# Scores that wait for five copied pairs, products mixed by chunk of keys, and copies between two norms' statistics and their use

**Profile.** How to read it: one execution, slowest core, us unless ns; L and a number is a source line. 1 busy time by engine, 2 the same in 40 slices (tenths; PEclk the granted TensorE clock), 3 DMA queues, 4 the chain that set the end, 5 groups by cost and what they waited for, 6 DMA issues and landing times.

```text
span 1383.2 us, 26632 instructions
## 1 busy us (share of the span) xinstructions
PE 1275.2 (92%) x8320; PEld 839.2 (61%) x8321; DVE 1035.3 (75%) x2246; ACT 888.9 (64%) x1434; POOL 223.7 (16%) x265
## 2 busy tenths in 40 slices
PE   5899999999999999999999789999999999999990
PEld 5668668687686686776866544555555555555540
DVE  5675877876877778768766668878787878787875
ACT  3577777676777766867777346666666666666650
POOL 1001003021030030210200321212121212121102
PEclk9999999999999999999999899999999999999995
DMA  9437245264262451643614992863636365611104
GB/s 363 153 112 246 85 173 193 65 245 140 105 250 84 160 204 65 230 141 114 247 70 163 355 357 63 303 232 94 232 94 232 94 230 195 204 23 23 23 9 129
DMA packets 71107, 224.77 MB, mean 163 GB/s; under 512 B 5718, under 2 KB 5956, under 8 KB 64916
## 3 DMA queue, kind: packets, MB, share of 16 engines
q1 hardware_dynamic: 64704, 210.03, 41.4%
q0 software_dynamic: 6336, 14.24, 5.0%
q10 hardware_dynamic: 28, 0.01, 0.0%
HBM read 177.78 MB, written 46.48 MB: 162 GB/s over the span
## 4 chain that ended last, share of the span: by engine, by line
PE 78%; DVE 9%; ACT 5%; issue 4%; DMA 1%; POOL 1%; DVEq 0%; ACTq 0%; POOLq 0%
PE bank L1678 9%; PE bank L1636 8%; PE bank L748 6%; PE bank L749 6%; PE bank L750 6%; PE bank L728 6%; PE bank L729 6%; PE bank L730 6%; PE bank L1599 4%; PE bank L1704 4%; PE bank L1620 3%; PE bank L738 3%; PE bank L1726 2%; PE bank L1645 2%; PE bank L1660 2%
## 5 line engine op out<-in xcount | busy, mean ns | idle before, releaser
L1636 PE MATMUL bank<-moe_w 128*128 128x257 f32 x768 | 189.8, 384 | 6.5 <-DVE moe_w L1023 6.5
L1636 PEld LDWEIGHTS bank<-moe_w 128*128 128x128 f32 x768 | 138.2, 192 | 25.7 <-DVE moe_w L1023 5.8
L728 PE MATMUL bank<-moe_w,arena 128*128 (+1 forms) x368 | 139.5, 379 | 0.7 <-DVE arena L591 0.7
L729 PE MATMUL bank<-moe_w,arena 128*128 (+1 forms) x368 | 139.5, 379 | 0.0
L730 PE MATMUL bank<-moe_w,arena 128*128 (+1 forms) x368 | 139.5, 379 | 0.0
L1678 PE MATMUL bank<-moe_w 128*128 128x512 f16 x384 | 114.4, 379 | 10.0 <-ACT moe_w L1080 7.0
L476 ACT ACTIVATE wosT<-moe_w,now_v_act 128x1024 f16 (+1 forms) x92 | 100.7, 1142 | 27.1 <-PE bank L750 27.1
L1066 ACT ACTIVATE moe_w<-bank,cols,ugain 128x512 f32<-128x512 f32 x96 | 74.6, 777 | 61.6 <-PE bank L1679 60.7
L546 DVE SCALAR_TENSOR_TENSOR arena<-bank,now_b,arena 128x512 f32<-128x512 f32 x92 | 69.0, 750 | 52.2 <-PE bank L730 48.1
L1285 DVE TENSOR_TENSOR moe_w<-bank,moe_w 128x512 f16<-128x512 f32 (+1 forms) x96 | 65.4, 689 | 48.3 <-ACT moe_w L1080 46.1
L421 POOL DMA_INDIRECT acc_rows<-arena,job_idx x23 | 36.7, 1597 | 393.7 <-DVE arena L623 393.7
(11 more groups left out here) (270 smaller groups left out, 3067.7 us busy)
## 6 DMA issues: line engine op xcount, KB each, us to landing
moe_w<-in_L_ffn_w_dram SPq DMA_DIRECT2D x46, 1024.0 KB, 6.2
moe_w<-w_halves SPq DMA_DIRECT2D x8, 4096.0 KB
moe_w<-in_L_ffn_w_dram SPq DMA_DIRECT2D x8, 4096.0 KB
w_halves<-moe_w SPq DMA_DIRECT2D x48, 512.0 KB, 3.7
arena<-in_ctx_dram SPq DMA_DIRECT2D x32, 384.0 KB
arena<-in_L_ffn_w_dram SPq DMA_DIRECT2D x10, 1024.0 KB, 4.9
blocks<-in_L_ffn_w_dram SPq DMA_DIRECT2D x8, 1024.0 KB, 4.8
arena<-in_L_ffn_b_dram SPq DMA_DIRECT2D x8, 1024.0 KB
```

What stands on the lines that cost most here:

```text
L728: nc.tensor.matmul(bank[fb % 2][:, :], xT_low[:, k, :], high, start=(k == 0), stop=False)
L729: nc.tensor.matmul(bank[fb % 2][:, :], xT_high[:, k, :], high, start=False, stop=False)
L1636: last = nc.tensor.matmul(bank[h][:, 0:KEYS], qkT[:, c, b, h * P:(h + 1) * P], cnT[:, b % 2, c, :], start=(c == 0), stop=(c == KC - 1))
```

**Old kernel.**

| what | before |
|---|---|
| time, median of 3 runs | 1384.32 us (1384.16 to 1385.14) |
| span of the profiled execution | 1383.2 us |
| TensorE matmul busy | 1275.2 us (92%) |
| VectorE busy | 1035.3 us (75%) |
| ScalarE busy | 888.9 us (64%) |
| GpSimd busy | 223.7 us (16%) |

**Computes.**

```python
x = x + _L0_xattn_ref(_layernorm(x), ctx_768, ...)   # norms of x and context, 16 heads of 64, Wo
x = x + _L0_attn_ref(_layernorm(x), W_qkv, W_o)      # 16 heads of 32, softmax(qkv @ qkv.T)
x = x + _L0_ffn_ref(_layernorm(x), gate_w, ...)      # top 2 of 8, 512 -> 2048 -> 512, layer norm
```

**Patch.** The first scores of a group wait for one copied pair less, and the third scores wait for all. `av` goes chunk by chunk through the keys, each with its own wait on the high part, where it waited for all three first. The layer norm is cut in two functions, statistics and use; between the two of the second `xn` norm stand the row scales and the residual add, and between the two of `y2` stands the copy of the first half of the heads' output. In the expert stage the lower bound of one tile, so far for the first expert alone, is taken for all eight.

```diff
@@ moe_dve
-            link(nc.vector.tensor_scalar(tiles[:, 0:1], tiles[:, 0:1], 1.0, None, ALU.max))
+            link(nc.vector.tensor_scalar(tiles[:, :], tiles[:, :], 1.0, None, ALU.max))
@@ layernorm
-            def layernorm(n, src, dst, done):
+            def ln_stats(n, src):
 
                 link = chain(dve, ln_step, 2 * n)
                 carry_wait()
@@ -1220,8 +1220,14 @@
                 carry_wait()
                 link(nc.vector.bn_aggr(mv[:, :], stats[:, :]))
                 nc.vector.tensor_scalar(mv[:, 1:2], mv[:, 1:2], EPS, None, ALU.add).then_inc(ln_var, 1)
+
+            def ln_apply(n, src, dst, done):
                 dve.wait_ge(ln_rstd, n + 1)
                 nc.vector.tensor_scalar(dst, src, mv[:, 0:1], rstd[:, 0:1], ALU.subtract, ALU.mult).then_inc(done, 1)
+
+            def layernorm(n, src, dst, done):
+                ln_stats(n, src)
+                ln_apply(n, src, dst, done)
 
             def xn_norm(n, g, second):
 
@@ -1419,20 +1425,26 @@
                 if nxt:
                     cn_stats(g, 6)
                     cn_apply(g, 6)
+                if nxt:
+                    dve.wait_ge(xn_done, 2 * (g + 1) + 1)
+                    ln_stats(ln + 1, xn)
                 if do_a:
                     row_scales(g, 0, 2)
-                if nxt:
-                    xn_norm(ln + 1, g + 1, 1)
-                    ln = ln + 2
                 if do_b:
                     dve.wait_ge(b_full, B_FILLS * (g - 1) + WS_AT + 1)
                     nc.vector.tensor_tensor(x_prev, x_prev, BK[:, :], ALU.add).then_inc(b_free, 1)
+                if nxt:
+                    ln_apply(ln + 1, xn, xn, xn_done)
+                    ln = ln + 2
+                if do_b:
                     dve.wait_ge(b_free, 1 + B_FILLS * (g - 1) + WS_AT + 1)
                     dve.wait_ge(y2_free, g)
-                    layernorm(ln, x_prev, y2[:, :], y_done)
-                    ln = ln + 1
+                    ln_stats(ln, x_prev)
                 if do_a:
                     m_copy(g, O_AT, oT[:, 0:4, :].rearrange("p m t -> p (m t)"), M[0][:, :])
+                if do_b:
+                    ln_apply(ln, x_prev, y2[:, :], y_done)
+                    ln = ln + 1
                 if do_b and not do_a:
                     scales_of()
                 if do_b:
@@ -1629,9 +1641,9 @@
                     at_least(pe, tp_free, (TP_FIRST + TP_FILLS * g) if b == 0 else tp(g, ("ct", b, 2)) + 1)
                 if b > 0:
                     pe.wait_ge(exp_done, HG * (bt - 1) + h + 1)
-                elif h == 0:
+                elif h in (0, 2):
                     for par in range(2):
-                        pe.wait_ge(qk_out[par], QK_PAIRS * (g + 1))
+                        pe.wait_ge(qk_out[par], QK_PAIRS * (g + 1) - (1 if h == 0 else 0))
                 for c in range(KC):
                     last = nc.tensor.matmul(bank[h][:, 0:KEYS], qkT[:, c, b, h * P:(h + 1) * P], cnT[:, b % 2, c, :],
                                             start=(c == 0), stop=(c == KC - 1))
@@ -1664,21 +1676,24 @@
 
                 at, n = ut_at(b, c), GB * g + b
                 ps = m_open(g, at)
+                columns = slice(c * P, (c + 1) * P)
+                for k in range(2):
+                    if c == 0:
+                        pe.wait_ge(p_high_done, 3 * n + k + 1)
+                    nc.tensor.matmul(ps[:, :], n_high[:, b % 2, k, columns], pT_high[:, k, :], start=(k == 0), stop=False)
+                    if c == 0 and k == 0:
+                        pe.wait_ge(n_low_done, n + 1)
+                    nc.tensor.matmul(ps[:, :], n_low[:, b, k, columns], pT_high[:, k, :], start=False, stop=False)
                 if c == 0:
-                    pe.wait_ge(p_high_done, 3 * (n + 1))
-                    pe.wait_ge(n_low_done, n + 1)
-                for i, (n_part, p_part) in enumerate(((n_high[:, b % 2], pT_high), (n_low[:, b], pT_high), (n_high[:, b % 2], pT_low))):
-                    if c == 0 and i == 2:
-                        m_ready(g, UT_AT + 4 * b)
-                        if b < GB - 1:
-                            pe.wait_ge(tp_free, tp(g, ("pt", b, 2)) + 1)
-                        else:
-                            pe.wait_ge(pt3_out, 2 * (g + 1))
-                    for k in range(2):
-                        nc.tensor.matmul(ps[:, :], n_part[:, k, c * P:(c + 1) * P], p_part[:, k, :], start=(k == 0 and i == 0), stop=False)
-                last = nc.tensor.matmul(ps[:, :], n_high[0:PART[2], b % 2, 2, c * P:(c + 1) * P], pT_high[0:PART[2], 2, :],
-                                        start=False, stop=True)
-                last.then_inc(m_full, 1)
+                    m_ready(g, UT_AT + 4 * b)
+                    if b < GB - 1:
+                        pe.wait_ge(tp_free, tp(g, ("pt", b, 2)) + 1)
+                    else:
+                        pe.wait_ge(pt3_out, 2 * (g + 1))
+                for k in range(2):
+                    nc.tensor.matmul(ps[:, :], n_high[:, b % 2, k, columns], pT_low[:, k, :], start=False, stop=False)
+                nc.tensor.matmul(ps[:, :], n_high[0:PART[2], b % 2, 2, columns], pT_high[0:PART[2], 2, :],
+                                 start=False, stop=True).then_inc(m_full, 1)
 
             def o_proj(g, i):
                 ps = m_open(g, O_AT + i)
```

**After the run.** Run time stayed within half a per cent, down by 0.49%.

The changed kernel takes 1378.41 us, the median of 5 runs (1376.47 to 1379.40), where the kernel before takes 1384.16 us (1384.15 to 1385.14) beside it: 5.75 us less, a ratio of 0.9951 with a 95% interval of 0.9939 to 0.9962. The ratio is not that of the two medians, which would be 0.9958; it puts the saving at 6.8 us, between 5.3 and 8.4 us. Either way that is about half of the 11.9 us forecast. The median lies 0.4 us above the range's upper end, 1378 us; the ratio applied to the 1384.32 us on which the forecast rests gives 1377.5 us, just inside. The profiled execution has a span of 1377.8 us, against 1383.2 us.

The account below looks back on a forecast made before the run. TensorE was taken to set the time in the attention stage, with short waits at known places. The terms 6.4 + 5.2 + 0.3 = 11.9 us off 1384.3 gave 1372.4 us, range 1367.5 to 1378.

Parts of the forecast that it names:

- The first scores: Attention stage, all eight groups: TensorE's 6.5 us wait for the last copied pair disappears; 6.4 us counted.
- The products by chunks of keys: Last batch of a group: TensorE's 1.17 us idle time moves behind the first four products; 0 to 1 us in all.
- The norms' order: Second norm's output: rows about 1.1 us earlier, ahead of TensorE, which waited 5.4 us in six groups; 5.2 us counted.
- The rival that was named: Row scales behind statistics hold ScalarE up, delaying next copied pairs some 2 us in eight groups; about 1388 us, slower 0.04.

**Why the prediction was half right.**

- **The first scores.** The prediction took the wait for the last copied pair, 6.5 us over eight groups, as won but for 0.1 us, since nothing behind it was nearer. That was right in mechanism and size: with this edit alone the kernel took 1378.54 us against 1384.97 us, 6.4 us less, an inner group took 91.72 us against 92.59 us, and no other wait of TensorE grew in its inner groups.
- **The products by chunks of keys.** It said that the idle time would move from in front of the first product to in front of the low ones, for 0 to 1 us in all. In the group read, 1.17 us ahead of the first product became 0.21 us there and 0.95 us ahead of the low products. VectorE's three subtractions, 2.01 us, decide in either order, so hardly any gain is to be seen. No run tried this order alone.
- **The norms' order.** It said that the normalised rows of `y2` would come about 1.1 us earlier, and that TensorE's 5.4 us of waiting for them would be won but for 0.2 us. The first half held: against the end of the heads' output the rows came 1.7 us earlier, before TensorE asked for them, and the root waits were filled. The second half is the step that failed: of the 0.90 us that TensorE waited in each of six groups, some 0.2 us were won. Beside TensorE runs a second row of work from the same starting point, the end of the heads' output: ScalarE copies it, scales the transposed rows and sums two blocks of weights, 6.36 us; then VectorE scales, chooses experts, splits weights, adds, norms, routes and scales the queries, 10.32 us. It reaches the next group's first pair 16.8 us after the start, with or without the change. TensorE reached it after 17.4 us before, wait included, so the second row had 0.58 us to spare. Taking 0.9 us or so off TensorE made that row the later one. TensorE now waits 0.48 us ahead of the first pair, and 0.22 us ahead of the third for VectorE's copy of the first: 0.90 - 0.48 - 0.22 = 0.20 us are left. With the reordered norms alone a group took 92.38 us against 92.59 us, and the kernel 1384.40 us against 1384.97 us.
- **The main cause of the measured 5.75 us** is therefore the scores' wait: alone it saves 0.87 of the 1.04 us that an inner group lost. The norms' gain was held back by VectorE standing idle for 1.34 us ahead of row scales that wait for ScalarE's sums, with the choice of experts, which was ready to run, behind them in its list. With the row scales moved behind that choice the kernel took 1373.50 us, 11.5 us less than before. That this is close to the 11.9 us forecast is partly luck, since it took an edit that the forecast did not have.
- **The rival that was named.** It was that the row scales, now behind the statistics, would hold ScalarE up and with it the next group's pairs. The place was right and the link wrong: with these row scales put back in front, ScalarE began 0.23 us earlier, and a group still took 91.54 us, because ScalarE's next copy then waits for TensorE. The pairs wait for VectorE, whose row of work ends no later than before the change; it is TensorE that comes earlier.
- **The first transition** also gave back more than it won. From the first transposes of probabilities in the first group to those in the second the changed kernel took 94.12 us, and 92.81 us before, both with two stretches at 1.2 GHz on the way. TensorE waits there for ScalarE's copy of the first pair, 2.34 us (0.14 us before the change), and ScalarE had waited 2.43 us for a store of weights before its last scaling (1.70 us before the change). Here, once and not in eight groups, the delay by ScalarE that the named rival spoke of did come; with the first row scales put back in front 1.56 us of it were still there. What sets the end of that store was not tried.

The Trainium skill, "TensorE: Matmul & The Clock Gate", section "Architectural detail: the array is 16× 32×32, not 1× 128×128", says that VectorE's and ScalarE's queues are strictly first in, first out. The traces agree: VectorE idled 1.34 us ahead of the row scale though the logits' matmuls, 0.95 us from 477.55 us on, had ended 1.1 us before that row scale began, and the same choice ran in that time once it stood ahead in the list. The Trainium skill's "Perfetto Trace Analysis", section "Optimization Strategy", advises to find the gaps on the engine that should be busy and what blocks them. That names the waits here; what closing one is worth showed only when the second row of work up to the next meeting point was summed: 0.58 us a group at most, of a gap of 0.90 us, and 0.21 us as measured.

**What to carry to other kernels.**

A wait's length is about the most that its removal gives: 0.87 us a group for the wait of 0.80 us behind which nothing else was late. Ahead of counting it, follow the other engines from the wait to the next places where the engine meets them, and see how long before it they arrive. Here that was 0.58 us at the first place, which bounded the gain of a 0.90 us wait, and the second place took 0.22 us more. And where an engine's list has a wait for another engine, look for work behind it that is ready: moving a single call behind it gave 4 to 5 us.

**What was not expected of the hardware.**

The time of the changed kernel spreads over 2.9 us, that of the kernel before over 1.0 us in the same job and over 5.9 us in the 14 runs of the later one, and part of such a spread can be seen in the traces. After the wait of 2.34 us in the first transition TensorE's granted clock averaged 0.59 over the next 4 us, a mix of 1.2 and 2.4 GHz, and the stretch from the end of that wait to the second group's first transposes of probabilities took 18.22 us. With the first row scales put back, TensorE waited 1.56 us at the same place, the clock stayed at 1.00, and the stretch took 16.73 us. From the windows of the changed kernel (stretch, length, busy time of TensorE, its weight loads, VectorE, ScalarE and GpSimd, granted clock, DMA share, GB/s):

```profile
125.00:129.00 4.00, 3.88 (x35) 3.79 (x36) 2.13 (x4) 1.31 (x3) 2.22 (x4) 0.59 0.43 173
129.00:133.00 4.00, 4.00 (x41) 3.88 (x42) 2.64 (x2) 2.83 (x4) 1.64 (x1) 1.00 0.14 55
```

And of the kernel with the first row scales put back, over that stretch:

```profile
121.90:138.60 16.70, 15.97 (x139) 14.24 (x139) 10.38 (x23) 11.42 (x23) 5.72 (x6) 1.00 0.45 161
```

So the wait was followed by a slower stretch that cost 1.5 us more. The wait alone does not bring it about. Ahead of the output projection of the first transition TensorE waited 2.35 us in the changed kernel (first line) and in the one with the reordered norms alone (second line):

```profile
105.92 7.14 PE L1719 MATMUL bank<-moe_w 128*128 128x256 f32 x32 [2.35 <-ACT moe_w L1053]
```

```profile
104.73 8.83 PE L1716 MATMUL bank<-moe_w 128*128 128x256 f32 x32 [2.35 <-ACT moe_w L1053]
```

From 104 to 113 us the clock averaged 1.00 in the first and 0.81 in the second, and the same 32 matmuls took 1.7 us longer. Between 30 and 735 us the traces show three such stretches at 1.2 GHz in the kernel before and three in the changed one, two with the scores' wait alone, one each with the norms' order alone and with the second row scales later, and none with the first row scales put back. So a difference of a few microseconds between two single traces can be this. None of the stretches lies in the five inner groups of any trace, so the group lengths above are free of it. What decides where they fall is not shown.
